# A fused cross-attention and FP4 feed-forward kernel: the issue order of four engines is written anew

**Profile.** One profiled execution on the slowest core, in us unless ns is written; L12 is line 12 of the kernel. 1 busy time (PEld: TensorE's weight loads), 2 busy tenths in 40 slices (PEclk: granted clock), 3 DMA queues, 4 the chain that ended last, 5 costly groups with the idle time before them and its releaser, 6 DMA issues.

```text
span 129.5 us, 1848 instructions; the slowest of 8 cores (127.1 to 129.5 us)
## 1 busy us (share of the span) xinstructions
PE 88.9 (69%) x552; PEld 57.9 (45%) x552; DVE 110.5 (85%) x229; ACT 69.1 (53%) x122; POOL 85.7 (66%) x100
## 2 busy tenths in 40 slices
PE   0245259159439496799966997592999968356991
PEld 0235038137325382355423654260575746335770
DVE  0446998999999998999999999994999999999301
ACT  3012378446449462948437959366376660955330
POOL 6009578994999909165644999579977998562230
PEclk9999999999999999689997699999599999996899
DMA  3899960000000000000000000000000002001022
GB/s 84 204 258 287 314 244 6 0 3 0 0 0 0 0 3 8 0 0 0 0 0 5 0 3 0 0 0 0 0 5 0 0 0 81 0 11 75 0 81 81
DMA packets 2968, 5.67 MB, mean 44 GB/s; under 512 B 336, under 2 KB 720, under 8 KB 2960
## 3 DMA queue, kind: packets, MB, share of 16 engines
q1 hardware_dynamic: 2960, 5.57, 13.9%
HBM read 4.52 MB, written 1.05 MB: 43 GB/s over the span
## 4 chain that ended last, share of the span: by engine, by line
DVE 55%; issue 18%; POOL 9%; DMA 7%; PE 7%; SPq 2%; DVEq 0%; POOLq 0%
DMA w_v<-w_gu_dram 7%; DVE h_hl L1170 6%; DVE h_scale L1107 4%; DVE h_grid L1162 4%; DVE w_grid L977 3%; DVE h L1154 3%; DVE z L1083 2%; PE att_ps L1575 2%; DVE z L1079 2%; DVE ln_stats L856 2%; POOL h L437 2%; DVE dn_hi L991 2%; DVE h_scale L1112 2%; DVE w_scale L897 2%; DVE h_inv L1116 2%
## 5 line engine op out<-in xcount | busy, mean ns | idle before, releaser
L1552 PE MATMUL gu_ps<-wgu,zT 128*128 128x512 f16 (+1 forms) x144 | 35.6, 400 | 2.5 <-ACT up L715 2.5
L1552 PEld LDWEIGHTS gu_ps<-wgu,zT 128*128 128x128 f16 x144 | 14.6, 106 | 17.7 <-issue 8.2
L437 POOL TENSOR_TENSOR h<-h,h_inv 128x704 f32<-128x704 f32 x7 | 14.1, 2020 | 7.2 <-DVE h_inv L1116 6.6
L417 POOL TENSOR_TENSOR w_v<-w_v,w_inv 128x1024 f32<-128x1024 f32 (+2 forms) x5 | 10.1, 2025 | 10.1 <-DVE w_inv L920 9.9
L432 POOL TENSOR_TENSOR h<-up,silu 128x704 f32<-128x704 f32 x7 | 14.0, 1997 | 3.3 <-ACT up L715 3.3
L729 ACT ACTIVATE hT<-hT_ps 128x640 f16<-128x640 f16 (+1 forms) x16 | 11.5, 752 | 3.5 <-PE hT_ps L1563 3.5
L722 ACT ACTIVATE h_mag<-h 128x704 f32<-128x704 f32 x8 | 6.3, 790 | 12.8 <-POOL h L437 12.0
L705 ACT ACTIVATE silu<-gu_ps,gu_exp 128x256 f32<-128x256 f32 (+2 forms) x15 | 8.6, 571 | 6.1 <-PE gu_ps L1552 6.0
L1563 PE MATMUL hT_ps<-ident,h_hl 128*128 128x128 f16 x88 | 7.6, 236 | 5.8 <-DVE h_hl L1170 5.8
L897 DVE TENSOR_REDUCE w_scale<-w_v 128x32 f32<-128x512 f32 (+3 forms) x6 | 5.4, 902 | 6.1 <-DMA w_v<-w_gu_dram 6.1
L411 POOL TENSOR_TENSOR ln_rstd<-ln_vareps,minus_half 128x2 f32<-128x2 f32 x8 | 8.0, 1003 | 3.8 <-DVE ln_vareps L868 3.4
(11 more groups left out here) (147 smaller groups left out, 245.7 us busy)
## 6 DMA issues: line engine op xcount, KB each, us to landing
x_in<-x_dram SPq DMA_DIRECT2D x4, 256.0 KB, 10.5
xT_in<-xT_dram SPq DMA_DIRECT2D x4, 256.0 KB, 10.5
out_dram<-x SPq DMA_DIRECT2D x3, 256.0 KB, 2.0
w_v<-w_dn_dram SPq DMA_DIRECT2D x2, 352.0 KB, 10.3
w_v<-w_gu_dram SPq DMA_DIRECT2D x2, 256.0 KB, 3.8
w_v<-w_gu_dram SPq DMA_DIRECT2D x1, 512.0 KB, 8.0
w_v<-w_gu_dram SPq DMA_DIRECT2D x1, 384.0 KB, 9.3
out_dram<-x SPq DMA_DIRECT2D x2, 128.0 KB, 1.7
```

What stands on the lines that cost most here:

```text
L417: pool.tensor_tensor(v, v, over_pairs(w_inv[:, own(k)], c), ALU.mult).then_inc(w_v_ready, 1)
L437: pool.tensor_tensor(v, v, over_h_blocks(h_inv[:, n]), ALU.mult).then_inc(h_v_ready[n], 1)
L1552: last = pe.matmul(gu_ps[:, a * P:b * P], zT[q][:, t, zh, c, :], wgu[:, wh, c, a * P:b * P], start=(i == 0), stop=(i == len(steps) - 1))
```

**Timings so far.**

| what | before |
|---|---|
| median time | 131.0 us |
| profiled execution: its time, span of its slowest core | 131.38 us, 129.5 us |
| spans of the 8 cores | 127.1 to 129.5 us |
| DVE busy | 110.5 us (85%), 229 instructions |
| PE busy | 88.9 us (69%) |
| POOL busy | 85.7 us (66%) |
| ACT busy | 69.1 us (53%) |
| chain that ended last | DVE 55%, issue 18%, POOL 9%, DMA 7%, PE 7% |

**Computes.**

```python
x = x + xattn(layernorm(x), ctx)          # scores = x ctx^T, softmax, probs ctx
x = x + ffn(layernorm(x), w_gate, w_up, w_down)

def fp4_quant_dequant(x):                 # in blocks of 16 along the last axis
    scale = max(max(abs(xb)) / 6, 1e-12)
    return GRID[searchsorted(MID, abs(xb / scale))] * sign(xb) * scale
def fp4_linear(x, w):
    return einsum('bsk,nk->bsn', fp4_quant_dequant(x), fp4_quant_dequant(w))
h = silu(fp4_linear(x, w_gate)) * fp4_linear(x, w_up)
return fp4_linear(h, w_down)
```

**Patch.** The step lists of the four compute engines are permuted. Every step stays on its engine, with its operands and its waits. Left out below are the first parts of the lists of POOL, ACT and DVE; that of PE is whole.

```diff
@@ -534,81 +534,81 @@
...
+            scale_times_exponent(0)
             h_scale_high(0)
-            scale_times_exponent(0)
-            h_scale_high(1)
             h_scale_low(0)
             gate_times_up(2)
+            gate_times_up(3)
             z_scale_high(3)
-            scale_times_exponent(1)
             z_scale_low(3)
             z_over_scale(3)
-            h_scale_low(1)
-            gate_times_up(3)
             h_over_scale(2)
             h_over_scale(3)
+            h_scale_high(1)
+            h_scale_high(2)
+            scale_times_exponent(1)
+            h_scale_low(1)
             scale_times_exponent(2)
-            h_scale_high(2)
+            gate_times_up(4)
+            gate_times_up(5)
             h_scale_low(2)
-            gate_times_up(4)
             out_factor(0)
             out_factor(1)
-            gate_times_up(5)
             out_factor(2)
             h_over_scale(4)
+            h_scale_high(4)
             h_over_scale(5)
             scale_times_exponent(4)
-            h_scale_high(4)
+            h_scale_low(4)
             scale_times_exponent(5)
-            h_scale_low(4)
+            gate_times_up(6)
+            add_rows(0)
             h_scale_high(5)
-            add_rows(0)
-            gate_times_up(6)
+            add_rows(1)
             h_scale_low(5)
-            out_factor(3)
-            out_factor(4)
-            add_rows(1)
-            out_factor(5)
             h_over_scale(6)
             add_rows(2)
             h_over_scale(7)
+            out_factor(3)
+            out_factor(4)
+            out_factor(5)
             add_rows(3)
+            out_factor(6)
             add_rows(4)
-            out_factor(6)
-            out_factor(7)
             add_rows(5)
             add_rows(6)
+            out_factor(7)
 
         @block.scalar
         def _(act):
@@ -743,106 +743,106 @@
...
+            silu_of_gate(5, 1)
+            save_hT(0, 0)
+            save_zT(3)
             save_up(5, 0)
-            save_zT(3)
-            silu_of_gate(5, 1)
-            h_magnitude(3)
             save_up(5, 1)
-            save_hT(0, 0)
+            save_up(6, -1)
+            silu_of_gate(6, -1)
             save_hT(0, 1)
             save_hT(1, 0)
             save_hT(1, 1)
-            silu_of_gate(6, -1)
-            save_up(6, -1)
             h_magnitude(4)
+            h_magnitude(5)
+            save_hT(2, 0)
             scale_down(0)
-            save_hT(2, 0)
-            h_magnitude(5)
+            silu_of_gate(7, 0)
+            silu_of_gate(7, 1)
+            scale_down(1)
             save_hT(2, 1)
-            silu_of_gate(7, 0)
-            scale_down(1)
-            silu_of_gate(7, 1)
             save_hT(3, 0)
             save_hT(3, 1)
             scale_down(2)
-            h_magnitude(6)
             save_hT(4, 0)
             save_hT(4, 1)
+            h_magnitude(6)
+            h_magnitude(7)
             scale_down(3)
             save_hT(5, 0)
-            h_magnitude(7)
             save_hT(5, 1)
-            scale_down(4)
             save_hT(6, 0)
             save_hT(6, 1)
-            scale_down(5)
+            scale_down(4)
             save_hT(7, 0)
             save_hT(7, 1)
+            scale_down(5)
             scale_down(6)
 
@@ -1182,226 +1182,226 @@
...
-            mean_and_variance(0, 3, 0)
             w_scale_high(0)
-            moments(0, 3, 1)
             w_scale_low(0)
             w_times_scale(0, 0)
+            score_max(2)
+            score_bias(2)
             w_times_scale(0, 1)
-            prob_inverse(1)
-            w_reciprocal(3)
-            w_round_back(1)
             normalise(0, 0)
             normalise(0, 1)
-            w_inverse(3)
-            w_block_max(4)
+            minus_mean_of_x1(1)
             z_block_max(0)
-            w_round_back(2)
-            minus_mean_of_x1(1)
+            w_round_back(1)
+            mean_and_variance(0, 3, 1)
+            w_inverse(4)
             z_block_scale(0)
-            score_max(2)
             z_inverse(0)
-            score_bias(2)
-            w_times_scale(1, 0)
             z_over_scale(0)
-            mean_and_variance(0, 3, 1)
-            w_times_scale(2, 0)
+            prob_inverse(2)
             z_scale_high(0)
-            w_block_scale(4)
-            prob_inverse(2)
+            z_block_max(1)
+            z_round_up(0)
             z_scale_low(0)
-            w_reciprocal(4)
-            z_round_up(0)
-            w_tops(1)
             z_round_back(0)
-            w_inverse(4)
-            w_times_scale(2, 1)
             z_times_scale(0, 0)
+            add_attention(2, 0)
             z_times_scale(0, 1)
-            save_gu(2)
-            add_attention(2, 0)
+            moments(1, 2, 0)
             add_attention(2, 1)
-            moments(1, 2, 0)
             moments(1, 2, 1)
+            score_max(3)
             mean_and_variance(1, 2, 0)
-            z_block_max(1)
             mean_and_variance(1, 2, 1)
-            score_max(3)
             variance_plus_eps(1, 2)
             z_block_scale(1)
+            w_times_scale(1, 0)
+            w_top_of_matrix(1)
+            z_inverse(1)
             score_bias(3)
-            w_round_up(4)
-            z_inverse(1)
+            w_round_back(2)
+            w_top_exponent(1)
+            w_times_scale(2, 1)
+            w_times_scale(2, 0)
+            save_gu(2)
+            w_exponent(1)
+            prob_inverse(3)
+            w_exponent_inverse(1)
+            w_scale_high(1)
             normalise(2, 0)
-            w_top_of_matrix(1)
             normalise(2, 1)
             save_gu(4)
-            w_top_exponent(1)
             z_block_max(2)
-            w_round_back(3)
+            z_block_scale(2)
+            z_inverse(2)
             z_round_up(1)
-            w_exponent(1)
-            z_block_scale(2)
             z_round_back(1)
-            w_exponent_inverse(1)
-            z_inverse(2)
             z_times_scale(1, 0)
             z_times_scale(1, 1)
-            w_scale_high(1)
-            prob_inverse(3)
+            w_scale_low(1)
+            w_round_back(3)
+            w_times_scale(3, 1)
+            h_block_max(0)
+            h_block_scale(0)
+            w_round_up(4)
+            w_times_scale(3, 0)
             w_round_back(4)
-            w_scale_low(1)
-            w_times_scale(3, 0)
-            w_times_scale(4, 0)
             z_round_up(2)
-            h_block_max(0)
-            z_round_back(2)
-            wrap_down()
-            h_block_scale(0)
-            z_times_scale(2, 0)
             add_attention(3, 0)
             add_attention(3, 1)
+            h_inverse(0)
             moments(1, 3, 0)
-            h_inverse(0)
             moments(1, 3, 1)
-            h_block_max(1)
             mean_and_variance(1, 3, 0)
             mean_and_variance(1, 3, 1)
+            z_round_back(2)
+            z_times_scale(2, 0)
+            z_times_scale(2, 1)
+            h_block_max(1)
+            h_row_top(0)
+            h_exponent_inverse(0)
             h_block_scale(1)
-            w_times_scale(3, 1)
             h_inverse(1)
-            z_times_scale(2, 1)
             h_over_scale(1)
-            h_row_top(0)
+            norm_shift(3)
+            h_round_up(0)
+            w_times_scale(4, 0)
+            wrap_down()
             h_row_top(1)
-            norm_shift(3)
-            w_times_scale(4, 1)
-            h_round_up(0)
-            h_exponent_inverse(0)
-            h_exponent_inverse(1)
             h_round_back(0)
+            h_round_up(1)
+            h_round_back(1)
             z_block_max(3)
-            h_round_up(1)
             z_block_scale(3)
-            h_times_scale(0, 1)
             z_inverse(3)
             h_block_max(2)
-            h_round_back(1)
             h_block_scale(2)
+            w_times_scale(4, 1)
+            h_row_top(2)
+            h_times_scale(0, 1)
+            h_inverse(2)
+            h_block_max(3)
+            h_block_scale(3)
             h_times_scale(0, 0)
+            h_inverse(3)
             save_dn(2)
+            h_exponent(0)
+            h_exponent(1)
+            h_exponent(2)
+            h_exponent_inverse(1)
+            h_row_top(3)
+            h_exponent(3)
+            h_exponent_inverse(2)
             z_round_up(3)
-            h_inverse(2)
             z_round_back(3)
-            h_block_max(3)
             z_times_scale(3, 0)
             z_times_scale(3, 1)
-            h_block_scale(3)
-            h_row_top(2)
             save_dn(4)
-            h_inverse(3)
+            h_round_up(2)
+            h_round_back(2)
+            h_round_up(3)
+            h_times_scale(1, 0)
             h_times_scale(1, 1)
-            h_round_up(2)
-            h_exponent_inverse(2)
-            h_times_scale(1, 0)
-            h_round_back(2)
-            h_row_top(3)
-            h_exponent(0)
-            h_times_scale(2, 0)
-            h_round_up(3)
```

(262 more changed lines are left out.)

**Predicted.** The prediction took VectorE to bound the kernel. From 131.0 us it subtracted 1.0 us for the tail and 0.5 us for instruction lengths and pauses together, giving 129.5 us, range 126.5 to 133.0.

**Effect.** Run time went up by 6.2%.

The kernel became slower: 139.12 us median (138.59 to 139.57) against 130.93 us (130.58 to 131.43) in the same comparison, a ratio of 1.062 with a 95% interval of 1.057 to 1.067. That is 8.2 us more, and all cores share it: their spans went from 127.1 to 129.5 us before to 134.1 to 136.8 us after.

What follows compares the result with a forecast made beforehand.

Steps and rivals of the forecast that it cites:

- VectorE bounds the kernel: Whole span: VectorE is busy 110.5 of 129.5 us, idling almost only before the first weights and after its last h_hl.
- An order can win in three places: pauses, the tail, and the length of the instructions: VectorE's stream and the kernel's end: with instructions unchanged, only these three can shorten the time; length matters most, least certain.
- A small net gain, 0.5 us, for stretch and pauses together: VectorE's stream: changed meetings with POOL's work, plus h_exponent and h_row_top filling waits, save 0.5 us.
- h_hl instructions are held up while GpSimd (POOL) works: VectorE's h_hl: the same instruction took 1.99 us during POOL's 2.31 us product, 0.51 us when it met none.
- The tail is firmer: After the last h_hl: down(5) issued before tile 6's transposes lets tile 7's start with h_hl, 1.0 us less.
- The way to the other side: Two or three more 1.5 us stretches from POOL meetings, or gate and up waiting: about 133.5 us; slower's chance 0.28.

**Why the prediction was wrong.**

**The main cause.** The new order puts 57 VectorE steps right behind the step that they wait for; the old one has 6. In the traces a step that waits for its neighbour starts 0.035 us (median) after that one's end, any other 0.077 us before it. On an engine that bounds the kernel from the first weights to the last h_hl, this adds up. Shown: in the old order, with nothing moved but 201 waits for the neighbour added to VectorE's list, the kernel took 149.5 us against 131.15, 0.09 us for each wait; with 48 added waits it took 134.8 us, 0.08 us for each. In the new order, with steps of VectorE's list alone moved by at most three places so that these pairs fell from 57 to 15, it took 133.1 us where it had taken 139.1; with small random moves that left their number at 57 it took 139.2. By the price of the added waits the 51 new pairs account for 4.1 to 4.6 of the 8.2 us, a little over half. By the account of the traces, where the distances between neighbouring instructions (the gaps) grew by 6.3 us, it is more.

**"VectorE bounds the kernel": right**, and a reason to look at every tenth of a microsecond of its stream. It was 85% busy of the span before and 84% after, and its busy time rose from 110.5 to 115.5 us.

**"An order can win in three places: pauses, the tail, and the length of the instructions": this is the step that failed.** The distance between instructions was left out of the sum and so put at nothing, though the sign of it stood in the timeline before: most VectorE instructions start before the last one's end. At 0.08 to 0.09 us each, as the added waits measured it, 51 more such steps are 51 x 0.08 = 4.1 to 51 x 0.09 = 4.6 us. The diff showed it too: it moves block_max, block_scale and inverse, or round_up and round_back, next to each other time after time.

On the Trainium skill, "VectorE: DVE Perf Modes", section "The DRAIN you can't avoid": it reports that eight copies in a row took the same time with a semaphore after each and with one after the last alone, so that the semaphore "costs nothing extra here". By that measurement the 201 added waits would have left the time alone. The runs here measured 18.3 us for them, so for this kernel the measurement decides against it. The same section of the Trainium skill says that the next operation doesn't start before the pipeline is empty, but also "A next op that is not held starts earlier". The traces agree with the second sentence: where there is no wait, a start lies 0.077 us (median) ahead of the neighbour's end.

**"A small net gain, 0.5 us, for stretch and pauses together": wrong in sign.** Stretch is what instructions take beyond the shortest time of the same step in any trace; pauses are distances of over 0.2 us. By the sums over the traces, stretch grew by 1.6 us, and the pauses other than the one before the last instruction by 1.0 us (6.7 to 7.7 us): 2.6 us more instead of 0.5 us less. That h_hl instructions are held up while GpSimd (POOL) works, and that such meetings would change places, was seen rightly. Two rows of the timeline of the kernel after show one such meeting:

```profile
79.83 1.67 POOL L432 TENSOR_TENSOR h<-up,silu 128x704 f32<-128x704 f32 x1 [0.92 <-DVE h_grid L1162]
80.29 1.25 DVE L1054 TENSOR_SCALAR z_scale<-z_max 128x32 f32<-128x32 f32 x1
```

The same instruction of another pair of tiles took 0.18 us (at 54.52 us in the same trace); this one lasts from 80.29 to 81.54, and POOL's product ends at 79.83 + 1.67 = 81.50. The Trainium skill, "SBUF — State Buffer", section "SBUF: two separate sides", describes an exclusive port pair of the two engines, held for a whole instruction; the trace agrees with it, as the VectorE instruction ends 0.04 us behind POOL's. Summed up, stretch hardly moved: 27.3 to 28.9 us.

**"The tail is firmer: 1.0 us less, as down(5) no longer stands between TensorE's transposes of tiles 6 and 7": right on the core that was read, and worth nothing on half of the others.** The last h_hl and VectorE's last instruction, on the profiled core before:

```profile
120.32 0.51 DVE L1170 TENSOR_TENSOR h_hl<-h_grid,h_scale_lo 128x704 f16<-128x704 f16 x1
...
126.80 0.48 DVE L1178 SCALAR_TENSOR_TENSOR x<-att_ps,h_out,x 128x256 f32<-128x256 f32 x1 [5.84 <-PE att_ps L1575]
```

and on that of after:

```profile
128.78 0.52 DVE L1170 TENSOR_TENSOR h_hl<-h_grid,h_scale_lo 128x704 f16<-128x704 f16 x1
...
134.12 0.48 DVE L1178 SCALAR_TENSOR_TENSOR x<-att_ps,h_out,x 128x256 f32<-128x256 f32 x1 [4.70 <-PE att_ps L1575]
```

From the end of the one to the start of the other it took 6.0 us before and 4.8 us after. But before, four of the eight cores stood at 4.7 us already, and those with 5.7 to 6.1 us are just the four on which the granted clock was 0.50 (TensorE's lower level, 1.2 GHz) for 3.4 us from a time between 116.3 and 117.6 us on, while down(5) ran. On the four whose clock was full there, the old place of down(5) cost nothing. After, all eight cores have 4.7 to 4.8 us. The median moved from 5.2 to 4.8 us, so the term was 0.4 us and not 1.0.

**The way to the other side** was named as slower, at 133.5 us, by two or three more stretches of 1.5 us each from meetings with POOL, or by gate and up having to wait. The side was right and neither mechanism was the main one: stretch grew by 1.6 us in all, and TensorE's idle time before the matmuls of gate and up was 2.5 us before and 3.4 us after. The range ended at 133.0 us, below that rival's own 133.5. With 4.1 to 4.6 us for the neighbour waits the same sum would have come to 133.6 to 134.1 us, still 5.0 to 5.5 us short of the 139.1 measured. By the traces, VectorE's last instruction ended 8.5 us later: 6.3 us in the gaps (forecast at nothing), 2.6 us in stretch and the other pauses (forecast at 0.5 us less), and 0.4 us less in the tail (forecast at 1.0 us less).

**What stays open.** The added waits price 51 pairs at 4.1 to 4.6 us; the moves that removed 42 pairs won 6.0 us, 0.14 us each, and more than their gaps (3.8 us). So 3.6 to 4.1 of the 8.2 us are not covered by the price of the pairs. Part of it is stretch and pauses, which any new order shifts: random moves without a new pair cost the old order 2.0 us and the new order nothing. In the old order, moves that put in 52 pairs cost 3.2 us, only 1.2 us more than the random moves did. How stretch and pauses divide between meetings with POOL and the waits of the other engines wasn't taken apart. The orders of ScalarE, GpSimd and TensorE could not be tried one at a time, as every mix of old and new lists comes to a point where each engine waits for another.

**What to carry to other kernels.**

Where one in-order engine bounds the kernel with hundreds of short instructions, count the steps that wait for the step right before them and put an independent one between: 0.08 to 0.11 us each here, and small moves that cut 57 such steps to 15 were worth 6 us of 139, not all of it by the pairs themselves. A move can also lose, as the random ones in the old order did (2.0 us). To price such waits, add some to a kernel whose order stays, and use enough of them: 48 came near the noise of a changed order (2 us), 201 stood clear of it. And look at all cores before a stretch of one core's trace goes into the sum.

**What the runs showed that was not expected.**

The three parts of VectorE's stream (gaps between neighbours, stretch of instructions, pauses of over 0.2 us) don't change one by one. With the pairs of the new order spread, stretch fell by 9.5 us and pauses rose by 6.5 us, as if a step that is held up by POOL hid a wait that would come behind it; no run tested that. And 201 waits added to the old order raised the gaps by 21.4 us but the time by 18.3 us, while pauses fell from 11.8 to 8.2 us.
